# Second feed-forward of a vision transformer tower: the normalised rows are written by ScalarE as scale times row plus shift

## The diff under test

ScalarE takes over the three writes of the normalised rows. It computes `acc * rstd + shift` with `shift = -mean * rstd`, after the last slice of the tile's loop, where VectorE computed `(acc - mean) * rstd` in slice 5. VectorE forms the negated mean in a new small operation, and GpSimd multiplies it by `rstd` in another. The wait for the store of two tiles ago moves to ScalarE with the writes.

```diff
-    NS = 2 * CT + 1
+    NS = 2 * CT + 2
...
@@ ScalarE: body
                     if not core:
                         low_transposed(t - 1, j)
+                        normalised(t, j)
                         return
...
+                    if n == SL - 1 and tail:
+                        normalised(t, j)
+
+            def normalised(t, j):
+                act.wait_ge(shift_ready, t)
+                wait_stored(t, j)
+                for c in range(CT):
+                    nc.scalar.activation(hout[j][:, c, :], acc[:, c, :], ACT.Identity, scale=rstd[:, c:c + 1],
+                                         bias=shift[:, c:c + 1]).then_inc(h_ready, 1)
@@ VectorE: body
-                    if tail and n == 5:
-                        dve.wait_ge(rstd_ready, t)
-                        wait_stored(t, j)
-                        for c in range(CT):
-                            nc.vector.tensor_scalar(hout[j][:, c, :], acc[:, c, :], mv[:, c, 0:1], rstd[:, c:c + 1],
-                                                    ALU.subtract, ALU.mult).then_inc(h_ready, 1)
@@ VectorE: stats
                 dve.wait_ge(st_ready, NS * t + 2 * CT)
+                nc.vector.tensor_scalar(negm[:, :], mv[:, :, 0], -1.0, None, ALU.mult).then_inc(st_ready, 1)
                 nc.vector.tensor_scalar(ve[:, :], mv[:, :, 1], EPS, None, ALU.add).then_inc(st_ready, 1)
@@ GpSimd: body
                     pool.wait_ge(st_ready, NS * t)
                     pool.tensor_tensor(rstd[:, :], ve[:, :], mhalf[:, :], ALU.pow).then_inc(rstd_ready, 1)
+                    pool.wait_ge(rstd_ready, t)
+                    pool.tensor_tensor(shift[:, :], negm[:, :], rstd[:, :], ALU.mult).then_inc(shift_ready, 1)
```

More of the change, by code:

```diff
@@ L853, in ffn @@
     rstd = sb(n_("rstd"), [P, CT], F32)
+    negm, shift = sb(n_("negm"), [P, CT], F32), sb(n_("shift"), [P, CT], F32)
     mhalf = sb(n_("mhalf"), [P, CT], F32)
@@ L895, in ffn @@
     st_ready = sem(n_("st_ready"))
-    rstd_ready = sem(n_("rstd_ready"))
+    rstd_ready, shift_ready = sem(n_("rstd_ready")), sem(n_("shift_ready"))
     h_ready = sem(n_("h_ready"))
@@ L1064, in body, with wait_stored @@
                         third_part(t + 1, j)
+                    if n == SL - 1 and tail:
[6 more added lines that the diff above has]
+                                         bias=shift[:, c:c + 1]).then_inc(h_ready, 1)
+            def wait_stored(t, j):
+                if isinstance(t, int):
+                    wait(act, stored[j], 16 * ((t - 1 - j) // 2))
+                else:
+                    act.wait_ge(stored[j], (t - 1 - j) * 8)
             def low_transposed(t, i):
```

## The computation

```python
def _layernorm(x, axis=-1, eps=1e-05):
    m = jnp.mean(x, axis=axis, keepdims=True)
    v = jnp.var(x, axis=axis, keepdims=True)
    return (x - m) / jnp.sqrt(v + eps)

def _L1_ffn_ref(x, w1, b1, w2, b2, router_w, router_b, w_down, w_up):
    orig_out = gelu(x @ w1 + b1) @ w2 + b2                 # 192 -> 768 -> 192
    gate_probs = softmax(xf @ router_w + router_b)         # 3 experts, best 2 kept, renormalised
    ...
    down = einsum('td,edr->ter', xf, w_down)               # rank 8
    up = einsum('ter,erd->ted', gelu(down), w_up)
    return orig_out + einsum('ted,te->td', up, comb_w)

h = _layernorm(h + _L1_ffn_ref(h, ...))
```

## Where the time went without the edit

| | before |
|---|---|
| median of three runs | 3391.19 us |
| time of the profiled execution | 3398.22 us |
| its span in the trace | 3396.1 us |
| mean granted TensorE clock | 0.929 of full speed |
| TensorE matmul busy (whole span) | 3019.8 us, 89% |
| VectorE busy | 2484.3 us, 73% |
| ScalarE busy | 2172.7 us, 64% |
| GpSimd busy | 1858.5 us, 55% |
| 2995 to 3390 us (second feed-forward): TensorE / VectorE / ScalarE / GpSimd busy | 364.60 / 336.96 / 276.27 / 235.15 us |
| granted clock in that stretch | 0.98 |

### Profiler output for the unedited kernel

The page is one execution under the profiler, slowest core; times in us unless marked ns, Lnnn a source line. Parts: engine busy times, 40 slices in busy tenths (PEclk is TensorE's granted clock), DMA queues, the critical chain, the costliest instruction groups (busy, mean ns, idle before and its releaser), DMA issues. The chain is left out here.

```text
span 3396.1 us, 118029 instructions
## 1 busy us (share of the span) xinstructions
PE 3019.8 (89%) x42878; PEld 2286.2 (67%) x42879; DVE 2484.3 (73%) x5669; ACT 2172.7 (64%) x3891; POOL 1858.5 (55%) x2682
## 2 busy tenths in 40 slices
PE   4999999999997959999588888888888888879998
PEld 3777777777776947777366666666666666657776
DVE  3777777777773537777477777777777777758888
ACT  3777777777773337777266666666666666657776
POOL 2666666666664744444345555555554555456665
PEclk9999999999995579999699999999999999989999
DMA  2111111111114631111000000000000000011111
GB/s 82 46 53 45 53 46 52 47 51 51 47 40 129 198 73 56 56 55 49 18 14 17 14 14 14 14 14 16 16 14 14 14 14 14 16 37 51 49 50 48
DMA packets 141259, 144.67 MB, mean 43 GB/s; under 512 B 28463, under 2 KB 126402, under 8 KB 141042
## 3 DMA queue, kind: packets, MB, share of 16 engines
q1 hardware_dynamic: 115598, 123.90, 12.3%
q0 software_dynamic: 12944, 19.51, 1.9%
q10 hardware_dynamic: 12627, 0.05, 0.2%
HBM read 91.77 MB, written 51.66 MB: 42 GB/s over the span
## 5 line engine op out<-in xcount | busy, mean ns | idle before, releaser
L688 DVE TENSOR_REDUCE a_nmax<-a_F 69x2 f16<-69x786 f32 (+3 forms) x1152 | 1104.5, 979 | 355.9 <-PE a_F L498 203.8
L596 ACT ACTIVATE a_p<-a_S 128x788 f32<-128x788 f32 (+2 forms) x1152 | 884.9, 821 | 244.2 <-PE a_S L454 236.5
L749 POOL TENSOR_TENSOR a_settle<-a_settle 1x1 f32<-1x1 f32 x577 | 105.6, 183 | 640.8 <-DVE a_otok L702 278.9
L408 PE MATMUL a_F<-a_xs,sb_attn_hi 128*128 128x197 f16 x2313 | 424.2, 267 | 11.6 <-DVE a_nmax L688 4.6
L469 PE MATMUL a_F<-a_p,a_v 128*32 128x197 f32 (+1 forms) x6144 | 359.4, 350 | 0.2 <-DVE a_xtok L655 0.2
L408 PE MATMUL a_F<-a_xs,sb_attn_lo 128*128 128x197 f16 x1542 | 357.4, 266 | 0.0
L498 PE MATMUL a_F<-a_kq 32*128 32x197 f16 (+1 forms) x1536 | 211.2, 270 | 93.0 <-DVE a_nmax L688 62.3
L408 PEld LDWEIGHTS a_F<-a_xs,sb_attn_hi 128*128 128x128 f16 x2313 | 235.7, 104 | 67.4 <-issue 30.2
L810 POOL TENSOR_TENSOR a_xres<-a_xtok,sb_bo 128x384 f32<-128x384 f32 x128 | 128.4, 1003 | 246.7 <-DVE a_r L709 246.7
L822 POOL TENSOR_SCALAR a_h<-a_r,a_mv,a_rstd 128x192 f32<-128x192 f32 (+1 forms) x256 | 255.8, 1000 | 0.1
L498 PEld LDWEIGHTS a_F<-a_kq 32*128 32x128 f16 (+1 forms) x1536 | 82.2, 100 | 255.1 <-DVE a_nmax L688 132.8
(11 more groups left out here) (243 smaller groups left out, 8671.4 us busy)
## 6 DMA issues: line engine op xcount, KB each, us to landing
a_patch<-xp SPq DMA_DIRECT2D x64, 591.0 KB, 3.8
h<-a_h SPq DMA_DIRECT2D x128, 96.0 KB
x_xtok<-grouped SPq DMA_DIRECT2D x36, 288.0 KB
grouped<-x_h SPq DMA_DIRECT2D x36, 288.0 KB, 2.3
rt_xtok<-h SPq DMA_DIRECT2D x33, 288.0 KB, 4.1
f_xtok<-h SPq DMA_DIRECT2D x33, 288.0 KB, 3.0
out<-f_h SPq DMA_DIRECT2D x33, 288.0 KB, 2.4
rt_raw<-w SPq DMA_DIRECT2D x18, 384.0 KB, 3.9
```

The lines of the kernel that those rows point to most:

```text
L408: ins = nc.tensor.matmul(out, l, rr, start=n == 0, stop=n == len(pairs) - 1, skip_group_check=True)
L596: ins = nc.scalar.activation(probs[(k * U + idx) % SETS][kt][0:m, :, :], S[0:m, :, kt * NT:kt * NT + NT], ACT.Exp, scale=scale)
L688: ins = nc.vector.tensor_reduce(out=dst, in_=src, op=ALU.max, axis=AX.X, negate=True)
```

## Measured

Run time stayed within half a per cent, up by 0.15%.

| | before | after |
|---|---|---|
| median of 20 runs each, on the same chips | 3395.69 us | 3400.14 us |
| ratio, with its 95% interval | | 1.0015 (1.0009 to 1.0021) |
| profiled execution / its span | 3398.22 / 3396.1 us | 3398.47 / 3396.7 us |
| VectorE / ScalarE busy, 2995 to 3390 us | 336.96 / 276.27 us | 317.21 / 312.45 us |
| one tile, from one power for the norm to the next | 11.63 us | 11.73 us |

The kernel became 4.45 us slower, where 6.4 us less was forecast. The kernel before has a median of 3395.69 us over these 20 runs, against 3391.19 us over the three that the forecast started from, so what counts is the difference within this table. The granted clock is 0.929 in both (0.98 and 0.99 in the feed-forward), so it plays no part.

A forecast was written before the change was run, and what follows sets the result against it. TensorE was taken to set the pace in the second feed-forward, 33 tiles of about 11.7 us. A gain of 6.9 us less 0.5 us took 6.4 us off 3391.2 us: 3385 us predicted, range 3377 to 3394 us.

The forecast's parts named there:

- The gap on f_acc closes: TensorE's wait before a tile's first down product, for VectorE's late read of the Y banks, would close.
- That gap is worth 6.9 us: Closing TensorE's wait before each tile's first down product was counted as a gain of 6.9 us in all.
- The gap on f_lowc stays ... nothing that is removed lies in it: TensorE's wait before the transposes of f_lowc, 12.1 us in all, stays; its chain starts ahead of the normalising.
- this way to slower: GpSimd's extra operation and later split stretch VectorE's chain to f_lowc: 0.5 us a tile, 16 us, about 3401 us; chance 0.12.
- The negation costs nothing, the shift nothing but 0.5 us at the end: VectorE's negation, 0.17 us, falls where it waits for ScalarE anyway; after the last tile the shift adds about 0.5 us.
- ScalarE's three operations take 0.3 us each: ScalarE's three operations of 192 columns take 0.9 us a tile, which just fits before the product of f_lowT.
- The end: After the last tile of the second feed-forward, the shift adds about 0.5 us.

## Looking back

### Why the prediction was wrong

**The main cause.** The change lost what it gained because its small operation on GpSimd stood ahead of GpSimd's large ones. It put the residual and the split off, so that they fell on VectorE's operations from f_hl of slice 4 to f_lowc, for which TensorE waits: f_hl took 0.99 us instead of 0.61 us, f_lowf 0.77 us instead of 0.23 us. Moving that one operation behind the residual, with all else of the change kept, turned a kernel 0.15% slower (1.0009 to 1.0021) into one 0.15% faster (0.9975 to 0.9995), and a tile of 11.73 us into one of 11.36 us. Adding the negation and the shift to the kernel before, with nothing moved, cost as much as the whole change: 4.8 us. In the changed kernel it is the place of the shift that costs: with both operations kept and the shift behind the residual a tile takes 11.36 us, no more than the 11.40 us with both left out. How the 4.8 us in the kernel before divide between negation and shift was not tried. Nor is the residual the only work that matters: with it cut to one element the changed kernel was 0.61 us a tile slower than the kernel before with the same cut, 0.40 us of it because GpSimd's split, later too, fell on f_hl of slice 4 (0.96 us instead of 0.56 us).

**The gap on f_acc closes: right.** The prediction had VectorE reach f_acc earlier and the first down product go unhindered. The wait fell from 6.9 to 0.2 us.

**That gap is worth 6.9 us: mis-sized, and not kept.** The forecast counted the marked gap, 0.21 us a tile. Counted from start to start, TensorE gets from slice 2's up product to the first down product in 1.32 us instead of 1.71 us, so f_hl of slice 3 starts 0.39 us sooner after that product (4.32 instead of 4.71 us). The chain from there to f_lowc became 0.49 us longer (4.48 to 4.97 us). From the end of f_lowc to the next slice 2 it is 2.44 us in both. The tile is therefore 0.10 us longer, 3.3 us over 33 tiles. With both small operations left out the chain took 4.64 us, so 0.16 us of the 0.49 us come with the move of the rows alone, since VectorE then does these operations earlier against GpSimd (the residual starts 0.66 us after f_hl of slice 3 instead of 0.27 us), and 0.33 us with the small operations. There the move gained 0.23 us a tile, 7.6 us over 33 tiles, and that this lies near 6.9 us is partly luck: it is 0.39 us won and 0.16 us lost. End to end that kernel was 4.2 us below the kernel before (0.9991, 0.9981 to 1.0001).

**"The gap on f_lowc stays ... nothing that is removed lies in it": the step that failed.** It looked for removed operations in the chain and took the duration of the others as fixed. They are not: f_lowf took 0.23 us before and 0.77 us after, with the same operands. The wait for f_lowc went from 12.1 to 26.9 us. The prediction named this way to slower, at 0.5 us a tile, and that is what the gap grew by (0.40 to 0.90 us), but it gave slower a chance of only 0.12. That its 3401 us lies near the measured 3400.14 us is luck: it was a loss of 9.6 us on 3391.2 us, and the measured loss is 4.45 us on 3395.69 us.

**The negation costs nothing, the shift nothing but 0.5 us at the end: wrong for the shift.** They were judged by whether VectorE had idle time and whether ScalarE got the shift in time. Both held, and it was the work queued behind the shift that mattered. For the negation nothing here contradicts the forecast.

**ScalarE's three operations take 0.3 us each: mis-sized, without effect here.** They take 0.53 us each, and the three, which overlap, 1.41 us. Cut to 8 columns they took 0.94 us and the tile stayed at 11.73 us. The Trainium skill, page "ScalarE: Activation LUTs", section "What ACT_TABLE_LOAD costs", gives 186 ns plus 0.833 ns a column and about 93 ns for each operand read from a [128,1] tile; an estimate by that page is 532 ns for 192 columns and two such operands. The trace has 531 ns, and 377 ns for 8 columns where the page would make it 379 ns. They do become a limit when the tile is shorter: with GpSimd's residual cut, the changed kernel waited 0.26 us for f_lowT in every other tile.

**The end.** Forecast at 0.5 us, it grew by 1.5 us: from the last cast to f_lowc to the end of the span it is 9.9 us before and 11.4 us after. There the rows delay f_lowT (a wait of TensorE of 1.7 us in all, 0.7 us before), and negation, shift and three longer operations stand behind the last f_acc. 3.3 and 1.5 us give 4.8 us, and the two traces, from the first cast to f_lowc to the end of the span, 5.3 us (379.0 and 384.3 us), against a measured difference of 4.45 us between the medians.

### What to carry to other kernels

Before a small operation is given to an engine with idle time, look at what is queued behind it there, and at what that work does to its neighbour: a delay of 0.3 us on GpSimd, off every chain of waits, cost 0.33 us a tile through VectorE. Where two engines slow each other down, the duration of an operation in the profile belongs to its place in time, so compare the same operation in a tile where the other engine idles (here the last one) before a chain is taken as fixed. A gap need not be worth its length: the one of 0.21 us a tile here gave 0.39 us where it closed, and the chain behind it took 0.49 us back. Measure the tile as a loop, from start to start, rather than add gaps.

### What the runs showed of the hardware that was not expected

A VectorE operation on 9 columns took 0.16 us with GpSimd idle and 0.51 to 0.75 us beside GpSimd's elementwise work; one on 72 columns 0.23 and up to 0.78 us. GpSimd's power operation did not do this: f_kept and f_share ran beside it in 0.16 and 0.17 us. Cutting 2.0 us of GpSimd work a tile made the kernel before 26 us faster (0.9926, 0.9909 to 0.9942), although no wait in the groups of that kernel's TensorE, VectorE or ScalarE names the residual.
